# One block for the five stages of a two-layer cross-attention kernel, with handovers by semaphores and early loads for the next stage

## The diff under test

All engines now work in one block. Semaphores that a later stage waits on are made once in `keep`, and where a barrier stood there are waits for what the next stage needs. The output weights of layer 0 are loaded and split in the last but one batch of the first attention, into a buffer that they share with the contexts; the token part loads the rows of its group 0 when the scores of the batches before the last are done, and the last batch's rows are stored by the token part's queue. In the last token group contexts 0 and 1 of layer 1's attention are loaded, their statistics are taken in VectorE's loop over the feed-forward tiles, and context 0 is normalised ahead of the query rows; the other first loads of layer 1's attention are issued when the last down product is done. Buffers are laid out anew so that those in use at the same time lie apart.

```diff
-        loads, stores = s.sem("f_loads"), s.sem("f_stores")
+        loads, stores = s.sem("f_loads"), keep.fold_stored
...
-            sp.wait_ge(stores, 48)
...
             dve.wait_ge(rows_in_psum, 1)
+            nc.vector.tensor_tensor(keep.t_bias[:], ps[3][:, 0:TC], gkv[:], ALU.mult).then_inc(rows_done, 1)
             nc.vector.tensor_copy(u[:], ps[4][:, 0:D]).then_inc(rows_done, 1)
-            dve.wait_ge(rows_done, 1)
+            dve.wait_ge(rows_done, 2)
...
-        block = ctx.enter_context(nc.Block())
+        q_in_psum, q_ready = s.sem("q_q_in_psum"), keep.queries_ready
+        block = keep.block
...
+                sp.wait_ge(keep.weights_lo, 3)
                 for par in range(2):
...
+            pe.wait_ge(keep.fold_rows_done, 1)
             turn(Batch(0, 0))
+            pe.wait_ge(keep.weights_lo, 1)
+            pe.wait_ge(keep.fold_rows_done, 7)
             all_steps(pe, step)
...
+            act.wait_ge(keep.fold_stored, 48)
             all_steps(act, step)
...
+        keys_done, rows_done, k_hi, k_ready = keep.keys_done, keep.values_done, s.sem("a_k_hi"), s.sem("a_k_ready")
+        keep.keys_all, keep.values_all, keep.scores_all, keep.at_all = B * NK, B * MT, B * PAIRS, B * QUADS
+        keep.last_at = at[:, (B - 1) % 2]
...
+            def load_output_weights():
+                sp.wait_ge(filled, (B - 1) * FILLS)
+                sp.dma_start(keep.wo_raw, chunks(io.Wo)).then_inc(wo_loaded, 16)
...
-                store(b.prev())
+                if b.n == B - 2:
+                    load_output_weights()
+                if b.n < B:
+                    store(b.prev())
...
+            pe.wait_ge(keep.weights_lo, 3)
+            pe.wait_ge(keep.turned_ready, 2)
             all_batches(pe, batch)
...
+            def output_weights_hi():
+                act.wait_ge(wo_loaded, 16)
+                act.wait_ge(filled, B * FILLS)
+                nc.scalar.activation(keep.wo[HI][:], keep.wo_raw, ACT.Copy).then_inc(wo_hi, 1)
...
+                if b.n == B - 2:
+                    output_weights_hi()
...
+                if b.n == B - 2:
+                    output_weights_lo()
...
+            dve.wait_ge(keep.queries_ready, B // PER_STEP * DC)
             nc.vector.memset(tails, 0.0).then_inc(tail_zeroed, 1)
...
+                    if j == 6 and last:
+                        sp.wait_ge(proj_done, GROUPS * TG)
+                        for slot in range(2):
+                            load_context1(sp, d, io, keep, QuadBatch(0, slot))
...
+                if last:
+                    sp.wait_ge(down_done, GROUPS * DOWNS)
+                    keep.second_loads.ahead(sp)
...
-            sp.dma_start(wo_raw, chunks(io.Wo)).then_inc(wo_loaded, 16)
+            sp.wait_ge(keep.keys_done, keep.keys_all)
+            sp.wait_ge(keep.values_done, keep.values_all)
+            sp.wait_ge(keep.scores_done, keep.scores_all - keep.scores_all // d.B)
+            sp.wait_ge(keep.fold_stored, 48)
             for k in range(DC):
                 load_at(0, k)
+            for j in range(2):
+                load_w1(0, j)
...
             for j in range(2):
-                load_w1(0, j)
-            for j in range(2):
                 load_w2(j)
+            sp.wait_ge(keep.at_ready, keep.at_all)
+            sp.dma_start(keep.attn_dram[:, (d.B - 1) * d.N:].rearrange("(c p) n -> p c n", p=P),
+                         keep.last_at).then_inc(keep.attn_stored[(d.B - 1) % 2], 16)
...
             pe.wait_ge(wo_lo, 1)
+            pe.wait_ge(keep.at_ready, keep.at_all)
             pe.wait_ge(at_lo, DC)
...
+                if last:
+                    act.wait_ge(xo_ready, GROUPS * TG)
+                    context_norm(nc, act, d, keep, QuadBatch(0, 0), range(MT))
...
-            act.wait_ge(wo_loaded, 16)
-            nc.scalar.activation(wo[:, HI], wo_raw, ACT.Copy).then_inc(wo_hi, 1)
...
+                    if last and 10 <= n < 10 + 2 * MT:
+                        context_stats(nc, dve, d, keep, QuadBatch(0, (n - 10) // MT), [(n - 10) % MT])
+                        if (n - 10) % MT == MT - 1:
+                            if n < 10 + MT:
+                                dve.wait_ge(keep.mv1_set, 1)
+                            combine_stats(nc, dve, d, keep, QuadBatch(0, (n - 10) // MT))
                     if n % 2 == 1 and j + 2 < FC:
...
+                if last:
+                    for slot in range(2):
+                        context_inverse_std(nc, pool, d, keep, QuadBatch(0, slot))
...
+            nc.gpsimd.memset(keep.mv1[:], 1.0).then_inc(keep.mv1_set, 1)
...
+def load_context1(sp, d, io, keep, b):
+
+    MT = -(-d.M // P)
+    whole = P * (MT - 1)
+    wait(sp, keep.xk_ready, (b.n - 3) * MT)
+    src = io.ctx[bass.ds(b.n, 1), :, :].rearrange("b m t -> (b m) t")
+    cn = keep.second.cn[b.slot]
+    sp.dma_start(cn[:, 0:MT - 1, :], src[0:whole, :].rearrange("(t p) d -> p t d", p=P)).then_inc(keep.ctx1_loaded[b.slot], 16)
+    sp.dma_start(cn[0:d.M - whole, MT - 1, :], src[whole:d.M, :]).then_inc(keep.ctx1_loaded[b.slot], 16)
+
+
+def context_stats(nc, dve, d, keep, b, tiles):
+
+    dve.wait_ge(keep.ctx1_loaded[b.slot], (b.quad + 1) * 32)
+    for t in tiles:
+        rows = rows_of_tile(d, t)
+        nc.vector.bn_stats(keep.st1[0:rows, b.par, t, :], keep.second.cn[b.slot][0:rows, t, :]).then_inc(keep.st1_ready, 1)
+
+
+def combine_stats(nc, dve, d, keep, b):
+
+    MT = -(-d.M // P)
+    wait(dve, keep.shift_ready, b.n - 1)
+    for t in range(MT):
+        rows = rows_of_tile(d, t)
+        wait_alone(dve, keep.st1_ready, b.n * MT + t + 1, keep.passed)
+        nc.vector.bn_aggr(keep.mv1[0:rows, b.par, t, :], keep.st1[0:rows, b.par, t, :]).then_inc(keep.mv1_ready, 1)
+
+
+def context_inverse_std(nc, pool, d, keep, b):
+
+    MT = -(-d.M // P)
+    wait_alone(pool, keep.mv1_ready, (b.n + 1) * MT, keep.passed)
+    nc.gpsimd.tensor_scalar(keep.ve1[:, b.par, :], keep.mv1[:, b.par, :, 1], EPS, 1.0, ALU.add, ALU.mult).then_inc(keep.ve1_ready, 1)
+    nc.gpsimd.tensor_scalar(keep.neg1[:, b.par, :], keep.mv1[:, b.par, :, 0], -1.0, 0.0, ALU.mult, ALU.add).then_inc(keep.ve1_ready, 1)
+    pool.wait_ge(keep.ve1_ready, 2 * b.n + 1)
+    wait(pool, keep.xk_ready, (b.n - 1) * MT)
+    nc.gpsimd.tensor_tensor(keep.rs1[:, b.par, :], keep.ve1[:, b.par, :], keep.minus_half[:, 0:MT], ALU.pow).then_inc(keep.rs1_ready, 1)
+    pool.wait_ge(keep.rs1_ready, b.n + 1)
+    pool.wait_ge(keep.ve1_ready, 2 * b.n + 2)
+    nc.gpsimd.tensor_tensor(keep.shift1[:, b.par, :], keep.neg1[:, b.par, :], keep.rs1[:, b.par, :], ALU.mult).then_inc(keep.shift_ready, 1)
+
+
+def context_norm(nc, act, d, keep, b, tiles):
+
+    act.wait_ge(keep.shift_ready, b.n + 1)
+    for t in tiles:
+        rows = rows_of_tile(d, t)
+        wait(act, keep.sums1_done, b.n - 3)
+        nc.scalar.activation(keep.second.xk[b.slot][0:rows, t, :], keep.second.cn[b.slot][0:rows, t, :], ACT.Identity,
+                             bias=keep.shift1[0:rows, b.par, t:t + 1], scale=keep.rs1[0:rows, b.par, t:t + 1]).then_inc(keep.xk_ready, 1)
+
...
+class SecondLoads:
+
+    def __init__(self, nc, d, io, keep):
+        self.nc, self.d, self.io, self.keep = nc, d, io, keep
+        self.groups = d.B * d.N // (5 * P)
...
+    def ahead(self, sp):
+
+        keep = self.keep
+        first = [QuadBatch(0, slot) for slot in range(4)]
+        load_context1(sp, self.d, self.io, keep, first[2])
+        sp.wait_ge(keep.t_stored, 32 * (self.groups - 1))
+        sp.wait_ge(keep.c_stored, 16 * (self.groups - 1))
+        sp.wait_ge(keep.x1_stored, 16 * (self.groups - 1))
+        for b in first[0:3]:
+            self.queries(sp, b)
+        sp.dma_start(keep.second.bw[:].bitcast(F32), keep.B_dram.rearrange("h (c p) n -> p h c n", p=P)).then_inc(keep.b_loaded, 16)
+        for b in first[0:3]:
+            self.x1(sp, b)
+        load_context1(sp, self.d, self.io, keep, first[3])
 
...
+            sp.wait_ge(keep.t_stored, 32 * groups)
+            sp.wait_ge(keep.c_stored, 16 * groups)
+            sp.wait_ge(keep.x1_stored, 16 * groups)
...
-            layer_norm(QuadBatch(0, 0), range(MT))
             for k in range(TC):
                 fill_hi(QuadBatch(0, 0), k)
-            layer_norm(QuadBatch(0, 1), range(MT))
+            context_norm(nc, act, d, keep, QuadBatch(0, 1), range(MT))
             act.wait_ge(tail_zeroed, 1)
+            act.wait_ge(keep.t_stored, 32 * groups)
             all_batches(act, batch)
             values_hi(end)
...
+            pe.wait_ge(keep.tx1_ready, groups * 5)
...
-            dve.wait_ge(zeroed, 1)
-            for slot in range(2):
-                stats(QuadBatch(0, slot), range(MT))
-                combine(QuadBatch(0, slot))
             for k in range(TC):
                 fill_lo(QuadBatch(0, 0), k)
-            stats(QuadBatch(0, 2), range(MT))
-            combine(QuadBatch(0, 2))
+            context_stats(nc, dve, d, keep, QuadBatch(0, 2), range(MT))
```

(110 more changed lines are left out.)

139 lines of the change are left out of this document (58 added, 81 removed).

## What the kernel has to compute

```python
# layer 0, 16 heads of 32
q, k, v = x @ Wq + bq, ctx @ Wk + bk, ctx @ Wv + bv
attn = softmax(q * SCALE @ k.T) @ v
out = attn @ Wo + bo
h = layer_norm(out) * ln_g + ln_b
out = out + gelu(h @ W1 + b1) @ W2 + b2
x = x + out
# layer 1, one head
qn, kvn = layer_norm(x) * g_q + be_q, layer_norm(ctx) * g_kv + be_kv
q, k, v = qn @ Wq.T + bq, kvn @ Wk.T + bk, kvn @ Wv.T + bv
x = x + (softmax(q @ k.T) @ v) @ Wd.T + bd
```

## Where the time went without the edit

| | us |
|---|---|
| time, median of 3 runs | 2914.55 (2914.18 to 2916.81) |
| the profiled execution, its own time | 2914.24 |
| its span | 2912.5 |
| TensorE busy | 2764.2 (95%) |
| VectorE busy | 1706.5 (59%) |
| ScalarE busy | 1595.7 (55%) |
| GpSimd busy | 257.3 (9%) |

### Its profile

How to read it: one execution, slowest core, us unless ns; L and a number is a source line. 1 busy time by engine, 2 the same in 40 slices (tenths; PEclk the granted TensorE clock), 3 DMA queues, 4 the chain that set the end, 5 groups by cost and what they waited for, 6 DMA issues and landing times. The chain is left out here.

```text
span 2912.5 us, 62717 instructions
## 1 busy us (share of the span) xinstructions
PE 2764.2 (95%) x24452; PEld 2378.2 (82%) x24452; DVE 1706.5 (59%) x3369; ACT 1595.7 (55%) x3438; POOL 257.3 (9%) x345
## 2 busy tenths in 40 slices
PE   8999999999999999999999969999999998399999
PEld 5978888888888888888888848888888887399998
DVE  4156666666666666666666654645454543466664
ACT  2346666666666666666666634333333332377775
POOL 0000000000000000000000000322121212122222
PEclk9999999999999999999999979999999999699999
DMA  6411010101010101010101033140303120755552
GB/s 210 161 48 49 25 49 25 49 25 49 25 49 25 49 25 49 25 49 25 49 25 34 10 100 98 51 114 26 113 28 111 29 93 15 191 151 152 153 160 67
DMA packets 220879, 202.74 MB, mean 70 GB/s; under 512 B 95697, under 2 KB 190289, under 8 KB 220626
## 3 DMA queue, kind: packets, MB, share of 16 engines
q1 hardware_dynamic: 220626, 199.13, 23.8%
HBM read 159.88 MB, written 39.21 MB: 68 GB/s over the span
## 5 line engine op out<-in xcount | busy, mean ns | idle before, releaser
L965 DVE TENSOR_REDUCE a_nmax<-a_ps 100x1 f32<-100x722 f32 x512 | 459.1, 902 | 88.7 <-PE a_ps L712 83.9
L849 ACT ACTIVATE a_pr<-a_ps,a_nmax 100x722 f32<-100x722 f32 x512 | 439.9, 860 | 22.5 <-DVE a_nmax L965 17.2
L694 PE MATMUL a_ps<-wv_hl,a_cT 128*128 128x512 f32 (+1 forms) x1728 | 436.9, 400 | 0.0
L973 DVE COPY a_pT<-a_ps 128x300 f32<-128x300 f32 x512 | 239.1, 467 | 230.3 <-PE a_ps L725 226.9
L725 PE MATMUL a_ps<-ident,a_pr 100*128 100x100 f32 (+1 forms) x3072 | 360.4, 253 | 8.0 <-ACT a_pr L849 2.7
L694 PEld LDWEIGHTS a_ps<-wv_hl,a_cT 128*128 128x128 f32 (+1 forms) x1728 | 304.0, 182 | 71.6 <-issue 0.3
L725 PEld LDWEIGHTS a_ps<-ident,a_pr 100*128 100x128 f32 (+1 forms) x3072 | 289.7, 138 | 66.4 <-issue 54.6
L840 ACT ACTIVATE a_pT<-a_ps 128x300 f32<-128x300 f32 x512 | 215.5, 421 | 186.2 <-PE a_ps L725 184.1
L1272 PE MATMUL t_ring<-t_zT,t_w 128*128 128x320 f32 x1920 | 295.5, 309 | 0.0
L1272 PEld LDWEIGHTS t_ring<-t_zT,t_w 128*128 128x128 f32 x1920 | 288.9, 188 | 7.4 <-DVE t_zT L1433 0.7
L1278 PE MATMUL t_acc<-t_w,t_h_hl 128*128 128x512 f32 x1200 | 292.0, 395 | 0.0
(11 more groups left out here) (156 smaller groups left out, 3921.5 us busy)
## 6 DMA issues: line engine op xcount, KB each, us to landing
cn<-in_ctx_dram SPq DMA_DIRECT2D x32, 960.0 KB
b_cn<-in_ctx_dram SPq DMA_DIRECT2D x32, 960.0 KB
t_w_raw<-in_L_xattn_W_dram SPq DMA_DIRECT2D x96, 256.0 KB, 2.9
folded_queries<-t_wide SPq DMA_DIRECT2D x10, 960.0 KB, 5.2
b_tq<-folded_queries SPq DMA_DIRECT2D x64, 150.0 KB
xn<-in_x_dram SPq DMA_DIRECT2D x8, 800.0 KB
queries<-q_q SPq DMA_DIRECT2D x8, 800.0 KB, 4.5
a_qn<-queries SPq DMA_DIRECT2D x32, 200.0 KB, 5.5
```

The source lines that it names most:

```text
L694: last = nc.tensor.matmul(out[0:rows_of(t), :], cT[b.par][:, x, k, P * t:P * t + rows_of(t)], keep.wv_hl[:, y, k, :], start=(k, x, y) == ( ...
L849: nc.scalar.activation(pr[:, h % 4, :].rearrange("n (c m) -> n c m", c=2), scores(h % 2), ACT.Exp, bias=nmax[:, b.par, h:h + 1], accum_out ...
L965: nc.vector.tensor_reduce(nmax[:, b.par, h:h + 1], scores(h % 2), AX.XY, ALU.max, negate=True).then_inc(max_ready, 1)
L973: nc.vector.tensor_copy(pT[:, (h // 4) % 2, h % 4, 0:TB, :], turned_half(h, 0)[:, 0:AV].rearrange("p (t n) -> p t n", n=N)).then_inc(pT_re ...
```

## Timing with the edit

Run time went down by 1.9%.

The changed kernel took 2860.59 us (median of 4 runs, 2860.25 to 2862.72) against 2914.47 us, a ratio of 0.9814 (95% interval 0.9801 to 0.9826): 53.9 us less. The time lies in the forecast range and 3.6 us above the forecast of 2857.

A forecast was written before the change was run, and what follows sets the result against it. TensorE was taken to bound the kernel within its stages (2764.2 of 2912.5 us busy), the gain lying at the seams: 42 + 13 + 5 - 3 = 57 us off 2914.5; predicted 2857 us, range 2846 to 2872.

The forecast's parts named there:

- the two large seams: Token part to second attention, 42 us off, and first attention to token part, 13 us off.
- the two small ones: 5 us off at the two seams early in the kernel; about 3 us added by moved work and overlapping loads.
- late seam: Token part to second attention: loading two contexts and normalising one early removes 42 us of TensorE's 35.6 and 9.3 us waits.
- Middle seam: First attention to token part: early group 0 rows and earlier weight split take 13 off TensorE's 14.58 us wait.
- Early seams: Two early seams: 6.5 us behind the barrier and 2.0 us for a memset; new waits keep part, 5 us off.
- Added work: Output weights' split in the attention, statistics in VectorE's token loop and overlapping loads cost about 3 us.
- The way in which the time could have ended above 2914: Moved work ordered ahead of work feeding TensorE: seams keep all waits, 2921 us; chance of slower 0.02.

## Looking back

### Why the prediction was right, and where its terms were off

The prediction said: faster by 57 us, to 2857, because the next stage's first work would no longer begin behind a barrier. Measured were 2860.6 us, 53.9 us less. The direction, the two large seams and the main cause hold. Both large terms were too large, by 6.5 and 2.4 us, the two small ones are lost in the spread between executions, and one effect of about 6 us was not seen at all. That the total came within 4 us is therefore partly luck: an estimate without that effect (2860.6 + 6.3) is about 2867 us, in the stated range but 10 us above the forecast.

**The main cause** is the late seam, between the token part and layer 1's attention. Before, TensorE stood for 34.75 us until the first context was loaded and normalised. With the first contexts and queries loaded and the statistics taken late again, in one block and with all else as changed, the kernel took 2893.7 us, 31.5 us more by the ratios, and the wait was 34.7 us. From the last query product to the first output product it was 68.11 us before, 32.60 after, and 67.86 with the late contexts. The early loads and the early normalising are the gain; the barrier at this seam cost too little to be seen (67.7 to 68.1 us with it, 67.86 without).

**Late seam, forecast 42, measured 35.5 us.** The mechanism was right, and the normalising of context 0 did fit into ScalarE's idle time as said (3.69 us, 2.75 us of idle left). The prediction added two waits of TensorE, 35.6 us for the first normalised context and 9.3 us for splits, and took 42 of these 45 us off. The first went as a whole; the second stayed, 9.5 us after the change. It was no part of the first context's chain: 7.8 us of it stood in the second batch, where VectorE waited for the load of a further context. That load now comes earlier, and something else takes its place. VectorE's five score constants of the last group (4.4 us) and the landing of the last stores had lain hidden behind the 35 us of loading. Once that was gone they were in the open: VectorE took the first split at 2467.5 us (2463.7 without the constants) and TensorE waited 5.7 us. But taking the constants out didn't bring that back: the kernel took 2860.0 us. Without them the first sum over the contexts started 5.7 us earlier, then TensorE waited 4.1 us for a sum that stood in VectorE's order behind the statistics of the fifth context, a context that the queue issues only when the last store has landed (16.5 us from that store's issue to the load), and the product behind that wait took 4.13 us instead of 2.30 at a lower granted clock. With that load moved ahead of the stores too, the later half of the queries' store landed 16.1 us after its issue instead of 6.2, ScalarE stood 8.8 us for it ahead of its first exponential, and the kernel took 2863.5 us (ratio 0.9819, 0.9805 to 0.9832, against 0.9814). Why the store landed late isn't shown: it also took 15.2 us in the kernel before, where nothing was loaded ahead of it. Three waits stand close behind each other here; removing the first shows the next.

**Middle seam, forecast 13, measured 10.6 us.** The reason was right: with the weights loaded and split late again, the wait was 13.9 us (14.6 before, 4.1 after), and the projection started 9.7 us later. What the prediction left out is that the split of the attention rows stays: ScalarE and VectorE get to it only after the attention's last work, and its 2.6 and 3.0 us, partly at the same time, are the 4.1 us of wait that are left.

**Early seams, forecast 5, 2.6 us in these two traces.** The 6.5 us behind the barrier turned into 2.8 us of waiting for splits that VectorE does after its folding work; the 2.0 us for the memset became 1.2. But the stretch that holds them took 200.6 to 203.1 us in five kernels with this same code, and 203.0 to 203.7 us in three with the old one, so the gain lies between nothing and about 3 us.

**Added work, forecast 3, not to be told from nothing.** In these two traces the first attention took 2.1 us more, of which the split of the weights cost 0.3 us directly, by the times of the rows around it. The attention took 1512.8 to 1514.0 us in three kernels with the old code, 1512.5 to 1515.0 in four with the split and 1512.3 in the one with the split taken out. The changed kernel's trace is the longest of them. In it TensorE, busy for 13.6 of the 15 us from 1660 to 1675, was granted 0.52 of its clock from 1675 to 1690 us, that is mostly the 1.2 GHz level; in the kernel before it was 0.71, 0.95 and 0.74 in the three stretches of 5 us from 1675 to 1690. It takes no split for that: with five blocks and only the token part's buffers moved, so without a split there, it was 0.50 from 1680 to 1690 us too, and in the kernel without the score constants, which has the split, 1.00 and 0.66.

**Not foreseen: 6.3 us in the down product.** The change lays the token part's buffers out anew, which the prediction passed over. 1200 down matmuls took 285.7 us instead of 292.0. The new layout alone, in the kernel before, gave the same 285.7 us and a time 6.0 us below the one beside it (ratio 0.9977, 0.9967 to 0.9986). The split down weights moved 98,304 bytes back, with the buffers behind them moved forward, gave nothing (292.0 us, ratio 1.0007). So the layout is shown as the cause; which buffer, region or offset it is stays open. The other 1.8 us by which the token part was shorter were not taken apart; at the old pace its time differed by 2.8 us between two traces.

The way in which the time could have ended above 2914, with moved work standing in order ahead of what feeds TensorE, did not come about in the changed kernel. A late landing of the last store of the queries, one of its links, was seen in the kernel with one more early context; that the early load held it back isn't shown.

### What to carry to other kernels

At a seam between stages look for the load whose data the first matmul needs, and move that load with all the work between it and the matmul into the stage before, where the engine has idle time; taking only the barrier away gained next to nothing here. Before counting a wait as gain, list what else was finishing under its cover: stores that must land, small work at the end of an engine's order, the queue behind which the next loads stand. Ask of each wait in a sum what ends it: two waits in the same stretch need not go together. When buffers have to move, compare the mean time of the same matmuls before and after, since a layout can give or take as much as a small seam. And before a term of 2 or 3 us out of 2900 is called measured, look at the same stretch in other traces of the same code.

### What the runs showed of the hardware

- The same 1200 matmuls (128 x 512, three passes over high and low parts) took a mean of 395 or 390 ns depending only on where the token part's buffers lie, at the same count, order and waits.
- Of the last two 960 KB stores of the queries, the later landed 6.2 to 6.6 us after its issue in four kernels and 14.8 to 16.1 us in four others. In one of these a context's load had been issued 8 to 15 us ahead of it; in the kernel before, the DMA engines had moved nothing for the 10 us from 2470 us, ahead of its issue at 2482. What decides it isn't shown.
- In the 34.7 us in which TensorE stood idle the granted clock was 0.53 in the mean and 0.50 from 2485 us on, and in the 5 us of its first matmuls behind it (from 2515 us) it was still 0.50; in the changed kernel the mean from 2462 to 2482 us was 0.81.
- The same code was granted different clocks in different executions: at the end of the first attention, from 1680 to 1690 us, 0.95 and 0.74 in the kernel before, and 0.50 throughout with only buffers of a later stage moved.
